# An RWKV attention plus gated FFN kernel on eight cores: the weight loads of the first phase are issued two ahead

## The chip, the cores and the metric

The program runs on the 8 cores of one Trainium2 chip. Each core works on one of the 8 batch elements with a program of its own, and the cores exchange nothing. The metric is the device time in microseconds (us) of the slowest core. TensorE is called PE here, VectorE DVE, ScalarE ACT, GpSimd POOL and SyncE SP, as in the profile.

## The reference

```python
xn = layernorm(x)                                  # x: (8, 4096, 1024) f32
k = xn @ Wk.T ; r = xn @ Wr.T ; v = r              # C = 1024
y = wkv_scan(-exp(time_decay), time_first, k, v)   # recurrence over t = 0..4095
attn = (sigmoid(r) * y) @ Wo.T
gate = xn @ (w_gate / 127).T ; up = xn @ (w_up / 127).T    # H = 3072, int32 weights
ffn  = (silu(gate) * up) @ (w_down / 127).T
out  = x + attn + ffn
```

The recurrence keeps two decaying sums per channel, one of exp(k)·v and one of exp(k). Their quotient, with the present token weighted by exp(time_first), is y.

## The kernel before

The kernel has two phases. In the first one tokens are taken in 16 pieces of 256 (`for ch in range(NC1)`, line 569). For a piece the kernel normalises the tokens (stage_a), transposes them on PE into `xn_fm`, multiplies with the transposed Wk and Wr (stage_b), runs the two scans on DVE (stage_c_scans), forms the denominator (stage_c_stt), inverts it with Ln and Exp on ACT (stage_d), and multiplies the numerator with it on POOL (stage_e, line 551, output `outb`). Results go to DRAM: `xn_s` and `outp_s`. In the second phase (from line 627) tokens are taken in 8 pieces of 512; gate and up (lines 654 and 665), down (line 695) and the attention output (line 707) are multiplied there, from bf16 weights in DRAM.

PE wants the weights transposed, and the inputs hold them untransposed in f32 or int32. The first phase therefore also prepares them, in units. A unit is one 128-row block of a weight:

- a load by a DMA that POOL issues and that casts to bf16, into `pp_in[sl]` (lines 283, 306 and 332). There are two slots; slot 0 is wide enough for a block of w_down, and all of those blocks use slot 0.
- eight PE transposes into `psP` (lines 290 and 313; three times eight for w_down, line 341),
- an ACT copy out of PSUM, to `wkT`, `wrT`, `woT` (line 296) or to `pp_stage[ssl]` (lines 319 and 347),
- for the FFN weights a store by SP from `pp_stage` to `wgu_s` or `wdT_s` (lines 324 and 352).

The 16 units of Wk and Wr run ahead of the loop. The 64 others (8 of Wo, then 48 of w_gate and w_up in turn, then 8 of w_down) are spread over the loop, four after each stage_d (lines 583 to 586).

What sets the order: `Build.op` (line 49) appends every operation to the list of its engine in the order in which the Python code calls it, and each engine works through its own list in order. Waits between engines follow from the resources that an operation reads and writes. A load into slot sl waits for the transposes that last read the slot and for the slot's earlier load:

```python
bd.op("gpsimd", lambda e, ...: e.dma_start(out=pp_in[sl][:, 0:C], in_=src_ap),
      writes=[r_pp_in[sl]], dma_sem=f"d_pp{sl}")
```

Thus each engine has an order of its own, and moving a call in the code moves it only against other calls on the same engine. POOL's list holds, besides the loads, one multiplication of stage_e for each piece. SP's list holds the loads of x, the stores of `xn_s` and `outp_s`, and the stores of the units. Both halves of a w_gate/w_up pair write the same resource `r_wgu_s[hc]` (line 325), so that the second store waits for the first to land.

Of the kernel before, what the change touches and what calls it, by code (L numbers as in the profile page):

```python
# [13 lines left out]
P = 128  # L14
# [109 lines left out]
def build_program(T=4096):  # L124
# [28 lines left out]
    with contextlib.ExitStack() as top:  # L153
# [44 lines left out]
        with contextlib.ExitStack() as ph1:  # L198
# [79 lines left out]
            def pp_mat_unit(src_d, row_cc, dstT, r_dstT, nrowchunks=CC):  # L278
                sl = pp_mat_unit.ctr % 2
                pp_mat_unit.ctr += 1  # L280
                src_ap = dram_ap(src_d, row_cc * P * C, [[C, P], [1, C]])
                bd.op("gpsimd",
                      lambda e, sl=sl, src_ap=src_ap: e.dma_start(
                          out=pp_in[sl][:, 0:C], in_=src_ap),
                      writes=[r_pp_in[sl]], dma_sem=f"d_pp{sl}")

                def tr(e, sl=sl):
                    last = None
                    for cc in range(CC):
                        last = e.transpose(psP[sl][:, cc * P:(cc + 1) * P],  # L290
                                           pp_in[sl][:, cc * P:(cc + 1) * P], ident[:])
                    return last
                bd.op("tensor", tr, reads=[r_pp_in[sl], r_ident], writes=[r_psP[sl]])
                dst3 = dstT[:].rearrange("p (a b) -> p a b", b=C)
                bd.op("scalar",
                      lambda e, sl=sl, row_cc=row_cc: e.copy(
                          dst3[:, :, row_cc * P:(row_cc + 1) * P], psP[sl][:, 0:C]),
                      reads=[r_psP[sl]], writes=[r_dstT])
            pp_mat_unit.ctr = 0

            def pp_wgu_unit(src_d, hc, iu):
                sl = pp_mat_unit.ctr % 2
                pp_mat_unit.ctr += 1
                src_ap = dram_ap(src_d, hc * P * C, [[C, P], [1, C]])
                bd.op("gpsimd",
                      lambda e, sl=sl, src_ap=src_ap: e.dma_start(
                          out=pp_in[sl][:, 0:C], in_=src_ap),
                      writes=[r_pp_in[sl]], dma_sem=f"d_pp{sl}")

                def tr(e, sl=sl):  # L310
                    last = None
                    for cc in range(CC):
                        last = e.transpose(psP[sl][:, cc * P:(cc + 1) * P],  # L313
                                           pp_in[sl][:, cc * P:(cc + 1) * P], ident[:])
                    return last
                bd.op("tensor", tr, reads=[r_pp_in[sl], r_ident], writes=[r_psP[sl]])
                ssl = pp_mat_unit.ctr % 2
                bd.op("scalar",
                      lambda e, sl=sl, ssl=ssl: e.copy(pp_stage[ssl][:], psP[sl][:, 0:C]),  # L319
                      reads=[r_psP[sl]], writes=[r_pp_stage[ssl]])  # L320
                dst = dram_ap(wgu_s, ((hc * 2 + iu) * CC) * P * P,
                              [[P, P], [P * P, CC], [1, P]])
                bd.op("sync",
                      lambda e, ssl=ssl, dst=dst: e.dma_start(out=dst, in_=pp_stage[ssl][:]),
                      reads=[r_pp_stage[ssl]], writes=[r_wgu_s[hc]], dma_sem=f"d_pps{ssl}")

            def pp_wd_unit(dc):
                sl = 0
                pp_mat_unit.ctr += 1
                src_ap = dram_ap(wd_d, dc * P * H, [[H, P], [1, H]])  # L330
                bd.op("gpsimd",
                      lambda e, sl=sl, src_ap=src_ap: e.dma_start(
                          out=pp_in[sl][:, 0:H], in_=src_ap),
                      writes=[r_pp_in[sl]], dma_sem=f"d_pp{sl}")
                for g in range(3):
# [9 lines left out]
                    ssl = (pp_mat_unit.ctr + g) % 2  # L345
# [9 lines left out]
                          dma_sem=f"d_pps{ssl}")  # L355

# [4 lines left out]
            for cc in range(CC):  # L361
                pp_mat_unit(wk_d, cc, wkT, r_wkT)
            for cc in range(CC):
                pp_mat_unit(wr_d, cc, wrT, r_wrT)
# [9 lines left out]
            pp_idx = 0  # L374

# [213 lines left out]
            while pp_idx < len(pp_units):  # L589
                pp_units[pp_idx]()  # L590
                pp_idx += 1
# [170 lines left out]
```

How the kernel before makes its waits and increments, by code:

```python
        def emit(e, wl=wl, fn=fn, sem=sem, inc=inc):  # L77
            for s, v in wl:
                e.wait_ge(self.sems[s], v)
            inst = fn(e)
            inst.then_inc(self.sems[sem], inc)
# [10 lines left out]
        def emit(e, sem=sem, val=val):  # L92
            e.wait_ge(self.sems[sem], val)
```

## Time and profile before

| what | us |
|---|---|
| two executions without a profile | 2022.04 and 2259.77, median 2140.9 |
| the profiled execution | 2017.16 |
| its span, slowest core (core 6) | 2015.6 |
| spans of the eight cores | 2001.3 to 2015.6 |
| PE busy | 1524.5 (76%) |
| DVE busy | 627.7 (31%) |
| ACT busy | 466.8 (23%) |
| POOL busy | 121.7 (6%) |

The span runs from the first to the last instruction of the core; the time around it is the launch. The loop of the first phase ends near 740 us of the span, and the rest is the second phase. In rows of the timeline the first number is the start, the second how long the merged piece took, and what stands in brackets is the idle time ahead of it and what ended it. "POOL DMA" is the time that POOL spends on issuing, not the transfer.

### The profile page before, as it was taken

The page shows a single profiled execution, that of the slowest core. Times are in us where ns is not written, and L with a number is a line of the kernel's source. Part 1 is how long each engine was busy: PE and PEld are TensorE (multiplying, and loading weights), DVE is VectorE, ACT ScalarE, POOL GpSimd, SP SyncE. Part 2 cuts the span into 40 slices and gives each one's busy share as a digit, 9 for nine tenths or more (in the row PEclk, how much of TensorE's full clock was granted, in tenths as well). Part 3 has the DMA queues.
Part 4 walks back from the last instruction along what each step waited for, and adds up shares of the span by engine and source line. Part 5 has one row for each costly group of instructions (what it writes and reads, how often), then busy time and mean ns, then how long its engine had stood idle before and what let it go on. Part 6 is the DMA issues. An engine that isn't in the chain of part 4 may idle for free.

```text
span 2015.6 us, 24823 instructions; the slowest of 8 cores (2001.3 to 2015.6 us)
## 1 busy us (share of the span) xinstructions
PE 1524.5 (76%) x8089; PEld 800.3 (40%) x8192; DVE 627.7 (31%) x1094; ACT 466.8 (23%) x803; POOL 121.7 (6%) x112
## 2 busy tenths in 40 slices
PE   2655564655644219989999999998998998998995
PEld 2544454544543114434434433433433433433431
DVE  0467767768777002102102102202202202201201
ACT  2244545545455312101101101101201200100100
POOL 1011121121211100000000000000000000000000
PEclk9877677787876559999999999999999999999998
DMA  5313554544545777566567567557648638638641
GB/s 95 84 46 81 119 131 103 123 112 110 127 104 109 137 178 156 130 194 166 127 190 174 127 188 169 134 170 186 146 141 203 157 112 222 161 102 223 152 119 59
DMA packets 573612, 280.60 MB, mean 139 GB/s; under 512 B 477232, under 2 KB 526384, under 8 KB 573488
## 3 DMA queue, kind: packets, MB, share of 16 engines
q1 hardware_dynamic: 557744, 237.05, 46.3%
q0 software_dynamic: 15744, 41.95, 10.4%
q8 instruction: 71, 1.16, 0.3%
q14 instruction: 53, 0.43, 0.1%
HBM read 251.70 MB, written 52.43 MB: 151 GB/s over the span
## 4 chain that ended last, share of the span: by engine, by line
PE 71%; DVE 7%; ACT 7%; issue 7%; DMA 6%; DVEq 0%; SPq 0%; ACTq 0%; POOL 0%; POOLq 0%
PE psA L654 17%; PE psB L665 17%; PE psRb L695 10%; PE psR L451 5%; PE psK L451 5%; PE psB L695 4%; PE psA L695 4%; PE psRb L707 3%; DMA pp_in<-wd 3%; ACT S L534 2%; DVE sttb L388 2%; ACT S L530 2%; DVE res L716 1%; PE psB L707 1%; PE psA L707 1%
## 5 line engine op out<-in xcount | busy, mean ns | idle before, releaser
L654 PE MATMUL psA<-xnc,wgu 128*128 128x512 bf16 x1505 | 372.2, 389 | 61.4 <-DVE res L716 30.0
L673 ACT ACTIVATE sil<-psA,cst 128x512 f32<-128x512 f32 x192 | 131.9, 687 | 1035.2 <-PE psA L654 1035.2
L665 PE MATMUL psB<-xnc,wgu 128*128 128x512 bf16 x1504 | 363.5, 382 | 1.9 <-issue 0.2
L678 DVE SCALAR_TENSOR_TENSOR h_sb<-sil,cst,psB 128x512 bf16<-128x512 f32 x192 | 143.6, 748 | 598.1 <-PE psB L665 523.1
L654 PEld LDWEIGHTS psA<-xnc,wgu 128*128 128x128 bf16 x1536 | 152.3, 100 | 249.6 <-issue 75.9
L665 PEld LDWEIGHTS psB<-xnc,wgu 128*128 128x128 bf16 x1536 | 151.7, 99 | 186.0 <-issue 8.4
L695 PE MATMUL psRb<-wdt,h_sb 128*128 128x512 bf16 x752 | 194.3, 377 | 38.5 <-DVE h_sb L678 8.8
L716 DVE TENSOR_TENSOR res<-psRb,x 128x512 f32<-128x512 f32 x32 | 22.1, 692 | 525.4 <-PE psB L707 522.9
L451 PE MATMUL psK<-xn_fm,wkT 128*128 128x256 bf16 x1024 | 148.7, 293 | 3.1 <-ACT xn_fm L433 3.1
L451 PE MATMUL psR<-xn_fm,wrT 128*128 128x256 bf16 x1024 | 142.8, 286 | 7.4 <-ACT S L473 7.4
L695 PEld LDWEIGHTS psRb<-wdt,h_sb 128*128 128x128 bf16 x768 | 61.4, 96 | 171.4 <-issue 125.5
L313 PE MATMUL psP<-identsb,pp_in 128*128 128x128 bf16 x384 | 45.6, 305 | 99.8 <-ACT pp_stage L319 99.6
L451 PEld LDWEIGHTS psK<-xn_fm,wkT 128*128 128x128 bf16 x1024 | 107.6, 106 | 22.2 <-issue 3.6
L426 PE MATMUL psT<-identsb,xn_tok 128*128 128x128 bf16 x256 | 29.8, 308 | 114.3 <-DVE xn_tok L412 114.3
L451 PEld LDWEIGHTS psR<-xn_fm,wrT 128*128 128x128 bf16 x1024 | 104.9, 103 | 25.6 <-issue 8.7
L695 PE MATMUL psA<-wdt,h_sb 128*128 128x512 bf16 x377 | 112.7, 379 | 0.4
L695 PE MATMUL psB<-wdt,h_sb 128*128 128x512 bf16 x376 | 112.5, 379 | 0.4
L494 DVE TENSOR_TENSOR_SCAN zDb<-dv,zDb,S 128x256 f32<-128x256 f32 x128 | 93.1, 727 | 1.1 <-ACT zDb L484 1.1
L502 DVE TENSOR_TENSOR_SCAN zNb<-dv,zNb,S 128x256 f32<-128x256 f32 x128 | 92.8, 725 | 0.0
L551 POOL TENSOR_TENSOR outb<-S 128x2048 bf16<-128x2048 f32 x16 | 72.3, 4520 | 229.9 <-DVE S L544 229.8
L722 POOL DMA_DIRECT2D out<-res x8 | 6.0, 754 | 1277.4 <-DVE res L716 1277.4
L466 DVE TENSOR_TENSOR S<-S,psR 128x512 f32<-128x512 f32 x64 | 43.9, 685 | 118.4 <-PE psR L451 98.1
(58 smaller groups left out, 1076.6 us busy)
## 6 DMA issues: line engine op xcount, KB each, us to landing
wgu<-wgu_s SPq DMA_DIRECT2D x192, 512.0 KB, 4.5
wdt<-wdT_s SPq DMA_DIRECT2D x192, 256.0 KB, 2.8
x_tok<-x SPq DMA_DIRECT2D x16, 1024.0 KB, 6.1
x<-x SPq DMA_DIRECT2D x8, 2048.0 KB, 15.2
out<-res POOLq DMA_DIRECT2D x8, 2048.0 KB, 8.4
wgu_s<-pp_stage SPq DMA_DIRECT2D x48, 256.0 KB, 2.8
xn_s<-xn_fm SPq DMA_DIRECT2D x16, 512.0 KB, 5.7
outp_s<-outb SPq DMA_DIRECT2D x16, 512.0 KB, 5.8
```

The lines of the kernel that those rows point to most:

```text
L313: last = e.transpose(psP[sl][:, cc * P:(cc + 1) * P], pp_in[sl][:, cc * P:(cc + 1) * P], ident[:])
L451: last = e.matmul(psx[pk][:, half * TT1:(half + 1) * TT1], wT[:, cc_i * C + cc_o * P: cc_i * C + (cc_o + 1) * P], xn_fm[sl][:, cc_i * TT1: ...
L466: lambda e, sl=sl, c0=c0, pk=pk: e.tensor_tensor(out=S4[sl][:, c0 * TT1:(c0 + 2) * TT1], in0=S1[sl][:, c0 * TT1:(c0 + 2) * TT1], in1=psR[p ...
L494: lambda e, sl=sl, ol=ol, cc=cc, b0=b0: e.tensor_tensor_scan(out=zDb[sl][:, b0 + 1: b0 + 1 + TT1], data0=bass.AP(dv, cc, [[CC, P], [0, TT1]]),
L502: lambda e, sl=sl, ol=ol, cc=cc, b0=b0: e.tensor_tensor_scan(out=zNb[sl][:, b0 + 1: b0 + 1 + TT1], data0=bass.AP(dv, cc, [[CC, P], [0, TT1]]),
L551: bd.op("gpsimd", lambda e, sl=sl: e.tensor_tensor(out=outb[0][:], in0=S5[sl][:], in1=S6[sl][:], op=ALU.mult), reads=[r_s5[sl][cc] for cc ...
L654: last = e.matmul(psA[pab][:], wgu_t[wsl][:, (iu * CC + cc) * P:(iu * CC + cc + 1) * P], xnc[sl][:, cc * TT2:(cc + 1) * TT2], start=(cc == ...
L665: last = e.matmul(psB[pab][:], wgu_t[wsl][:, (iu * CC + cc) * P:(iu * CC + cc + 1) * P], xnc[sl][:, cc * TT2:(cc + 1) * TT2], start=(cc == ...
L673: lambda e, pab=pab: e.activation(out=sil_b[pab][:], in_=psA[pab][:], func=AF.Silu, scale=cst[:, 3:4]),
L678: lambda e, hc=hc, pab=pab: e.scalar_tensor_tensor(out=h_sb[:, hc * TT2:(hc + 1) * TT2], in0=sil_b[pab][:], scalar=cst[:, 4:5], in1=psB[pa ...
L695: last = e.matmul(bank_t[ts * 2 + dh][:], h_sb[:, hc * TT2 + ts * P: hc * TT2 + (ts + 1) * P], wd_t[wsl][:, dh * 512:(dh + 1) * 512], star ...
L707: last = e.matmul(bank_t[ts * 2 + dh][:], otc[sl][:, hc2 * TT2 + ts * P: hc2 * TT2 + (ts + 1) * P], woT[:, hc2 * C + dh * 512: hc2 * C + ( ...
```

## The change

Each function that makes a unit no longer appends its operations at once. It returns `dma_part` (the load), `cmp_part` (transposes, copy and store) and its slot. A driver, `pp_drip`, appends the compute part of a unit and then the loads of up to two units behind it, if the unit that last used their slot has had its compute part appended. Before the loop the loads of the first two units are appended, and the Wk and Wr units are written in the same pattern. Loads, waits, buffers, transposes, copies and stores are the same in number and kind.

```diff
@@ pp_mat_unit (pp_wgu_unit and pp_wd_unit are cut in two in the same way)
-                bd.op("gpsimd",
-                      lambda e, sl=sl, src_ap=src_ap: e.dma_start(
-                          out=pp_in[sl][:, 0:C], in_=src_ap),
-                      writes=[r_pp_in[sl]], dma_sem=f"d_pp{sl}")
...
+                def dma_part(sl=sl, src_ap=src_ap):
+                    bd.op("gpsimd",
+                          lambda e, sl=sl, src_ap=src_ap: e.dma_start(
+                              out=pp_in[sl][:, 0:C], in_=src_ap),
+                          writes=[r_pp_in[sl]], dma_sem=f"d_pp{sl}")
+
+                def cmp_part(sl=sl, row_cc=row_cc):
...
+                return dma_part, cmp_part, sl
@@ ahead of the loop
-            for cc in range(CC):
-                pp_mat_unit(wk_d, cc, wkT, r_wkT)
-            for cc in range(CC):
-                pp_mat_unit(wr_d, cc, wrT, r_wrT)
+            startup = [pp_mat_unit(wk_d, cc, wkT, r_wkT) for cc in range(CC)]
+            startup += [pp_mat_unit(wr_d, cc, wrT, r_wrT) for cc in range(CC)]
+            startup[0][0]()
+            startup[1][0]()
+            for i, u in enumerate(startup):
+                u[1]()
+                if i + 2 < len(startup):
+                    startup[i + 2][0]()
@@ new functions
+            def pp_can_dma(j, cmp_done):
+                sj = pp_get(j)[2]
+                for i in range(j - 1, -1, -1):
+                    if pp_get(i)[2] == sj:
+                        return i < cmp_done
+                return True
+
+            def pp_drip(n_units):
+                nonlocal pp_idx, pp_dma_idx
+                while pp_idx < n_units:
+                    while pp_dma_idx <= pp_idx:
+                        pp_get(pp_dma_idx)[0]()
+                        pp_dma_idx += 1
+                    pp_get(pp_idx)[1]()
+                    pp_idx += 1
+                    while (pp_dma_idx < min(pp_idx + 2, len(pp_units))
+                           and pp_can_dma(pp_dma_idx, pp_idx)):
+                        pp_get(pp_dma_idx)[0]()
+                        pp_dma_idx += 1
@@ after stage_a_post(1), before the loop
+            while (pp_dma_idx < min(2, len(pp_units))
+                   and pp_can_dma(pp_dma_idx, pp_idx)):
+                pp_get(pp_dma_idx)[0]()
+                pp_dma_idx += 1
@@ in the loop, after stage_d(ch)
-                n_units = (len(pp_units) * (ch + 1)) // NC1
-                while pp_idx < n_units:
-                    pp_units[pp_idx]()
-                    pp_idx += 1
+                pp_drip((len(pp_units) * (ch + 1)) // NC1)
```

What the change moves is seen in each engine's order. On POOL, at the start of the program, up to the second multiplication of stage_e, the order before is (line 283 is a load, 551 the multiplication):

```order
L283 DMA pp_in<-Wk 128x1024 x8
L283 DMA pp_in<-Wr 128x1024 x8
L283 DMA pp_in<-Wo 128x1024 x4
L551 TENSOR_TENSOR outb<-S_0 128x2048
L283 DMA pp_in<-Wo 128x1024 x4
L551 TENSOR_TENSOR outb<-S_1 128x2048
```

And of the changed kernel, at the same place (line 285 is the load, 313 that of w_gate and w_up, 596 the multiplication):

```order
L285 DMA pp_in<-Wk 128x1024 x8
L285 DMA pp_in<-Wr 128x1024 x8
L285 DMA pp_in<-Wo 128x1024 x6
L596 TENSOR_TENSOR outb<-S_0 128x2048
L285 DMA pp_in<-Wo 128x1024 x2
L313 DMA pp_in<-wg 128x1024
L313 DMA pp_in<-wu 128x1024
L596 TENSOR_TENSOR outb<-S_1 128x2048
```

The Wk and Wr loads stand as they stood. From the first multiplication on, two loads that stood behind each multiplication now stand ahead of it; the pattern goes on to the w_down blocks.

On POOL, at the end of the first phase, before (332 is the load of a w_down block):

```order
L551 TENSOR_TENSOR outb<-S_1 128x2048
L332 DMA pp_in<-wd 128x3072 x4
L551 TENSOR_TENSOR outb<-S_0 128x2048
L332 DMA pp_in<-wd 128x3072 x4
L551 TENSOR_TENSOR outb<-S_1 128x2048
```

And of the changed kernel (343 is the load of a w_down block):

```order
L343 DMA pp_in<-wd 128x3072
L596 TENSOR_TENSOR outb<-S_1 128x2048
L343 DMA pp_in<-wd 128x3072 x4
L596 TENSOR_TENSOR outb<-S_0 128x2048
L343 DMA pp_in<-wd 128x3072 x3
L596 TENSOR_TENSOR outb<-S_1 128x2048
```

Here one load moved ahead of each of the first two multiplications, and none ahead of the last. On PE, ACT, DVE and SP every instruction, with the semaphores that it waits for, stands where it stood; only line numbers differ.

## Rows read from the trace of the kernel before

**Rows 1.** The page, busy tenths of each engine in 40 slices of the span.

```profile
PE   2655564655644219989999999998998998998995
...
DVE  0467767768777002102102102202202202201201
```

**Rows 2.** Who waited for whom, whole span: us in total, times, longest us.

```profile
PE psP L313 <- ACT pp_stage L319: 99.6, 12, 8.6
...
PE psP L341 <- DMA pp_in<-wd: 68.4, 8, 9.8
...
PE psP L290 <- DMA pp_in<-Wk: 17.3, 5, 7.7
...
PE psP L290 <- DMA pp_in<-Wr: 15.4, 8, 2.6
```

**Rows 3.** Timeline of POOL, 328 to 366 us, a middle stretch of the loop.

```profile
328.41 4.52 POOL L551 TENSOR_TENSOR outb<-S 128x2048 bf16<-128x2048 f32 x1 [16.33 <-DVE S L544]
332.88 0.59 POOL L306 DMA_DIRECT2D pp_in<-wg  x1
...
347.50 0.53 POOL L306 DMA_DIRECT2D pp_in<-wg  x1 [13.50 <-PE psP L313]
365.56 4.51 POOL L551 TENSOR_TENSOR outb<-S 128x2048 bf16<-128x2048 f32 x1 [16.67 <-DVE S L544]
```

**Rows 4.** Timeline of PE, 345 to 368 us.

```profile
345.90 1.91 PE L313 MATMUL psP<-identsb,pp_in 128*128 128x128 bf16 x16
356.04 1.92 PE L313 MATMUL psP<-identsb,pp_in 128*128 128x128 bf16 x16 [8.22 <-ACT pp_stage L319]
...
367.04 1.03 PE L451 MATMUL psR<-xn_fm,wrT 128*128 128x256 bf16 x8 [0.66 <-ACT S L473]
```

**Rows 5.** Timeline of ACT, 361 to 363 us.

```profile
361.25 1.01 ACT L319 COPY pp_stage<-psP 128x1024 bf16<-128x1024 bf16 x1 [1.79 <-PE psK L451]
362.16 0.60 ACT L461 ACTIVATE S<-psK 128x512 f32<-128x512 f32 x1
```

**Rows 6.** Timeline of DVE, 362 to 375 us.

```profile
362.10 3.25 DVE L544 SCALAR_TENSOR_TENSOR S<-S,euv,zNb 128x256 f32<-128x256 f32 x8
365.26 0.68 DVE L466 TENSOR_TENSOR S<-S,psR 128x512 f32<-128x512 f32 x1
...
374.02 1.48 DVE L388 BATCH_NORM_STATS2 sttb<-x_tok 128x6 f32<-128x512 f32 x2
```

**Rows 7.** Timeline of SP, 355 to 363 us.

```profile
355.75 7.04 SPq L324 DMA_DIRECT2D wgu_s<-pp_stage  x4
362.95 0.47 SPq L380 DMA_DIRECT2D x_tok<-x  x1
```

**Rows 8.** DMA issued at 358.4, 363.0, 370.1, 728.4, 641.6 us; last number: to landing.

```profile
wgu_s<-pp_stage SPq DMA_DIRECT2D x1, 256.0 KB, 2.7
...
x_tok<-x SPq DMA_DIRECT2D x1, 1024.0 KB, 6.0
...
outp_s<-outb SPq DMA_DIRECT2D x1, 512.0 KB, 5.4
...
outp_s<-outb SPq DMA_DIRECT2D x1, 512.0 KB, 5.0
...
wdT_s<-pp_stage SPq DMA_DIRECT2D x1, 256.0 KB, 6.6
```

**Rows 9.** DMA queues, 345 to 356 us: packets, MB, share of 16 engines' time.

```profile
q0 software_dynamic: 288, 0.52, 31.8%
```

**Rows 10.** Timeline of PE, ACT and POOL, 633 to 640 us, the first w_down unit.

```profile
633.72 1.87 PE L341 MATMUL psP<-identsb,pp_in 128*128 128x128 bf16 x16 [5.99 <-DMA pp_in<-wd]
637.98 1.01 PE L341 MATMUL psP<-identsb,pp_in 128*128 128x128 bf16 x8 [2.39 <-ACT pp_stage L347]
...
636.73 1.91 ACT L347 COPY pp_stage<-psP 128x1024 bf16<-128x1024 bf16 x2
...
639.54 0.53 POOL L332 DMA_DIRECT2D pp_in<-wd  x1 [14.90 <-PE psP L341]
```

More of the change, by code:

```diff
@@ L303, in pp_wgu_unit @@
                 pp_mat_unit.ctr += 1
+                ssl = pp_mat_unit.ctr % 2
                 src_ap = dram_ap(src_d, hc * P * C, [[C, P], [1, C]])
[L305 to L311, printed above, removed]
-                    for cc in range(CC):
-                        last = e.transpose(psP[sl][:, cc * P:(cc + 1) * P],
-                                           pp_in[sl][:, cc * P:(cc + 1) * P], ident[:])
-                    return last
@@ L316, in pp_wgu_unit, with dma_part @@
[L316 to L325, printed above, removed]
+                def dma_part(sl=sl, src_ap=src_ap):
+                    bd.op("gpsimd",
+                          lambda e, sl=sl, src_ap=src_ap: e.dma_start(
+                              out=pp_in[sl][:, 0:C], in_=src_ap),
+                          writes=[r_pp_in[sl]], dma_sem=f"d_pp{sl}")
@@ new lines, in cmp_part, with tr @@
+                def cmp_part(sl=sl, ssl=ssl, hc=hc, iu=iu):
+                    def tr(e, sl=sl):
+                        last = None
+                        for cc in range(CC):
+                            last = e.transpose(psP[sl][:, cc * P:(cc + 1) * P],
+                                               pp_in[sl][:, cc * P:(cc + 1) * P], ident[:])
+                        return last
+                    bd.op("tensor", tr, reads=[r_pp_in[sl], r_ident], writes=[r_psP[sl]])
+                    bd.op("scalar",
+                          lambda e, sl=sl, ssl=ssl: e.copy(pp_stage[ssl][:], psP[sl][:, 0:C]),
+                          reads=[r_psP[sl]], writes=[r_pp_stage[ssl]])
+                    dst = dram_ap(wgu_s, ((hc * 2 + iu) * CC) * P * P,
+                                  [[P, P], [P * P, CC], [1, P]])
+                    bd.op("sync",
+                          lambda e, ssl=ssl, dst=dst: e.dma_start(out=dst, in_=pp_stage[ssl][:]),
+                          reads=[r_pp_stage[ssl]], writes=[r_wgu_s[hc]], dma_sem=f"d_pps{ssl}")
@@ L329, in pp_wd_unit, with dma_part, cmp_part @@
                 pp_mat_unit.ctr += 1
+                ctr = pp_mat_unit.ctr
                 src_ap = dram_ap(wd_d, dc * P * H, [[H, P], [1, H]])
[L331 to L335, printed above, removed]
+                def dma_part(sl=sl, src_ap=src_ap):
+                    bd.op("gpsimd",
+                          lambda e, sl=sl, src_ap=src_ap: e.dma_start(
+                              out=pp_in[sl][:, 0:H], in_=src_ap),
+                          writes=[r_pp_in[sl]], dma_sem=f"d_pp{sl}")
+                def cmp_part(sl=sl, dc=dc, ctr=ctr):
+                  for g in range(3):
                     psl = (sl + g) % 2
@@ L374, in build_program, with pp_get @@
             pp_idx = 0
+            pp_dma_idx = 0
+            pp_pairs = []
+            def pp_get(i):
+                while len(pp_pairs) <= i:
+                    pp_pairs.append(pp_units[len(pp_pairs)]())
+                return pp_pairs[i]
+            def pp_can_dma(j, cmp_done):
[16 more added lines that the diff above has]
+                        pp_dma_idx += 1
             def stage_a_dma(ch):
```

33 lines of the change are left out of this document (16 added, 17 removed).

## Prediction, made before the changed kernel had run

> **What bounds the kernel now.** I read the busy tenths first, to see where the change can act. In the last 25 slices PE is at 8 to 10 tenths [rows 1]; that is the second phase, which the change doesn't touch. In the first 15 slices no engine is full: PE stands at 2 to 6, DVE mostly at 6 to 8 [rows 1]. There the engines hand work to each other, and only waits that end last count.
>
> The waits come next. Loads of weights are waited for at two places only: ahead of the loop, 17.3 + 15.4 = 32.7 us (Wk, Wr), and in the w_down units, 68.4 us [rows 2]. For w_gate and w_up there is no such row at all: their transposes (line 313) wait for the ACT copies, 99.6 us [rows 2]. The third view is the order of each engine. It tells what the change can reach: PE, ACT, DVE and SP keep their orders, and on POOL loads pass multiplications of stage_e, never other loads.
>
> **Ahead of the loop: 0.** POOL issued the first two loads and then each load as soon as its slot's transposes were done, for that was the order of its list. The changed code spells the same order out. All 16 loads and their waits are where they were, so the 32.7 us stay. Cost and gain are nothing, from both sides, since there is no moved instruction.
>
> **In the loop, the loads of w_gate, w_up and Wo: 0 gained.** Take the stretch from 328 to 366 us. The multiplication starts at 328.41, the first load follows at 332.88 and its neighbour right behind it [rows 3]. Their transposes start at 345.90 [rows 4]. That is 13 us after the issue, and even the w_down loads, three times as large, are waited for only 68.4 / 8 = 8.6 us each [rows 2]. So both are there 4 us or more before they are wanted. The transposes that come third and fourth start at 356.04 and wait for an ACT copy [rows 4], which stands behind stage_d in ACT's order. Their loads were issued from 347.50 on [rows 3], and the change does not move those: they wait for the transposes of 345.90.
>
> After the change the two loads ahead of 370 us go out when the third and fourth transposes are done. From transposes at 345.90 to the next load at 347.50 it is 1.60 us [rows 3, 4]; so the moved loads go at 356.04 + 1.60 = 357.64 and about 0.9 us later (half of the 1.91 us of sixteen transposes). They are over ten us earlier (before, they came after the multiplication of 365.56 + 4.51 us [rows 3]), and nobody wants them earlier. What is queued behind them on POOL is the multiplication at 365.56, which waits for DVE [rows 3]; the moved loads are issued 7 us before it, so it starts on time.
>
> **What the moved loads collide with: 0 to 1.5 us for a stretch.** Their new place is that of the four stores of the units, 355.75 to 362.79 [rows 7]. The second store was issued at 358.4 and took 2.7 us [rows 8]; it landed at 361.1, and the fourth copy started at 361.25 [rows 5] (the row names PE as the releaser, but `pp_stage` was what was missing). Behind this copy on ACT stands the Exp of stage_b, 362.16 to 362.76 [rows 5], and DVE takes its result at 365.26, coming straight from line 544 [rows 6]. Slack: 365.26 - 362.76 = 2.5 us. If the store takes d longer, the stretch takes max(0, d - 2.5) longer, since the PE group at 367.04 waits for what follows this step [rows 4].
>
> How large is d? The trace has no store to `wgu_s` beside such a load. The near row is a store of twice the size, also of 1024 pieces, that had two w_gate/w_up loads beside it: 5.4 us against 5.0 us for one that had no load beside it [rows 8]. That makes d = 0.4. The far row is a store of the right size issued at 641.6, two us behind a w_down load: 6.6 us [rows 8], so d = 6.6 - 2.7 = 3.9. A w_down load is three times as large and there is one instead of two. I take the near row for w_gate and w_up, d = 0.4, well inside the slack, cost 0. The bounds are 0 and 3.9 - 2.5 = 1.4 us for a stretch. There are 12 stretches with stores (48 stores by four); in 11 of them the moved loads are of w_gate and w_up, in the last it is the first w_down load, where I take the far row: 1.4 us once.
>
> The loads of x stand behind these stores on SP. One is issued at 362.95 [rows 7] and is wanted at 374.02 [rows 6]; with a transfer of 6.0 us [rows 8] there are 5 us left, more than d. Where the loads stood, the store of `outp_s` now has the queues to itself, 5.4 to 5.0 us [rows 8]; nobody in the first phase reads it. Gain 0.
>
> **The w_down units: 0.** The first w_down load passes a multiplication and is issued some ten us earlier. Before, its transposes waited 5.99 us for it and ran at 633.72 [rows 10]. That wait goes. What is late next is ACT: the copy of the first transposes starts at 636.73, when stage_d is done, and the third group, at 637.98, waits for this copy [rows 10]. The next load, at 639.54, waits for the third group, as all three groups read slot 0. So 637.98 stands, and 639.54 with it. The gain is 0; were ACT free, it would be at most 5.99. From there on each load waits for the transposes of the unit before in the same slot (as the one at 639.54 does [rows 10]); two ahead isn't allowed with one slot, and the 68.4 us remain but for that first wait. A wait is added for the multiplication between the fourth and the fifth load: it now stands behind the fifth load, and so behind the fourth unit's transposes, one unit later than before. What waits for it on SP is the store of `outp_s`, and behind that stand the fifth unit's stores. These are due when the fifth load has landed, 8.6 us or so after its issue [rows 2]; the multiplication is done 0.6 + 4.5 = 5.1 us after it [rows 3]. Cost 0; were it late by its whole 4.5 us, the copies behind the stores would be late, not the next load, which waits for transposes alone.
>
> **Sum.** 11 x 0 + 1.4 + 0 = +1.4 us on the profiled execution's 2017.16 us (span 2015.6 and 1.6 around it): 2018.6 us. The median of the two other executions, 2140.9, lies between 2022.04 and 2259.77; my number is for executions like the profiled one and the 2022.04. A measurement can tell about 2% (40 us) from no change.
>
> **A rule against the change.** While the loads of two units ran, the software queue had 31.8% of 11 us, that is 3.5 us of all engines' time [rows 9], and yet the 512 KB store beside it lost only 0.4 us [rows 8]. The 256 KB store beside a w_down load lost 3.9. The Trainium skill, "DMA: Bandwidth & Descriptors", section "Queues, rings and completion order", says that each DMA engine takes its queues in turn, a packet from one and then a packet from the next. By that rule a store made of small pieces gives a turn to the larger pieces of a load again and again, and would be held for most of the load's work. The second row agrees with it, the first hardly.
>
> **Rivals.**
> 1. The stores are held (by equal turns, the rule above). Mechanism: the second store of each stretch shares the DMA engines with the two moved loads and loses their whole 3.5 us [rows 9]; the fourth copy, the Exp, DVE and the PE group at 367.04 follow late. It decides from d = 2.5 on. Price: 11 x (3.5 - 2.5) + 1.4 = 12.4 us, so 2029.6; at d = 3.9 everywhere 12 x 1.4 = 17 us, so 2034. For it: the 6.6 us row. Against: the 5.4 row. To be slower by 2% it would need (40 / 12) + 2.5 = 5.8 us on each store, more than any row has.
> 2. The overlap does what it says: the waits for loads go, 68.4 + 17.3 + 15.4 = 101 us [rows 2], time 1916. For it: they are on the chain. Against: the order of POOL, where 16 + 7 of the loads behind those waits don't move against the transposes that free their slots.
> 3. The first w_down wait is worth its 5.99 us, because the copies could go early: 2012.6. Against: ACT's own order, with stage_d ahead of the copy.
>
> **How the numbers follow.** My case (within 3 us of 2018.6) has 0.78, rival 1 0.16, of which 0.04 is for something worse than it, over 40 us; rival 3 0.04, rival 2 0.02. Range: the two executions near each other are 4.9 us apart; from 2017.2 - 6.0 - 4.9 = 2006 to 2034 + 4.9, and some more for heavier stores, 2045. Faster by over 2%: 0.02, slower 0.04, within 0.94.
>
> **What would show it.** Right: the chain and the waits at w_down and at Wk/Wr keep their sizes, less 6 us of the first; loads at 357.6 and 358.5, ahead of the multiplication; the multiplication still released by DVE; the wait for `psP` at line 313 stays near 100 us; the distance from one multiplication to the next stays 37 us; the first transposes of w_down right behind stage_b, the third group still behind ACT. Rival 1: waits of ACT for stores to `wgu_s` longer by over 2.5 us in each stretch, and this distance longer. The prediction falls if a wait on the weight loads shrinks by more than 6 us, or if the second phase changes at all.

## The result, and the profile after

The change made the kernel slower by half a per cent: the ratio of its time to the time before is 1.005, with a 95% interval of 1.0033 to 1.0066. That is some 10 us. The profiled execution took 2029.89 us after 2017.16. I had forecast no change (+1.4 us) and had set the loss that came as rival 1, at 2029.6 us, with a chance of 0.16. Every ratio here is taken over the executions in which neither half of the chip ran slowed; slowed ones of either kernel took up to 2284 us.

The page of the changed kernel, slowest core (core 7), the span and the busy tenths that answer to [rows 1]:

```profile
span 2028.4 us, 24926 instructions; the slowest of 8 cores (2012.9 to 2028.4 us)
...
PE   2554564654654218999999998998998998998995
...
DVE  0467767767777201102202202202202201201201
```

The second phase looks as before. To see where the first one got longer I cut the span at three places that can be found in every core's timeline: the starts of the second and of the fourteenth multiplication on POOL (between them lie 12 periods of the loop, those with stores to `wgu_s`), and SP's issue of the first load of the second phase (`xnc`, line 631 before). For core 6 of the kernel before these are 181.47, 619.57 and 733.68 us. The table gives the means over the eight cores, from one profiled execution of each kernel; ACT's wait is that for stores to `wgu_s` in the list of waits, also the mean.

| kernel | to the 2nd multiplication | 12 periods | from there to `xnc` | second phase | span | ACT's wait for `wgu_s` |
|---|---|---|---|---|---|---|
| before | 178.0 | 437.9 | 115.0 | 1279.1 | 2010.1 | 42.6 |
| changed | 179.4 | 444.1 | 117.9 | 1279.0 | 2020.3 | 68.1 |

Of the 10.2 us, 6.2 came in the 12 periods and 2.9 in the part with the w_down units; 1.4 came ahead, in a stretch whose length also differs by 1 to 3 us between kernels that have the same program there (the next section shows some). So the loss is small and sits in two places, both with stores beside loads.

The stretch of [rows 3 to 7] in the changed kernel, first POOL's timeline:

```profile
347.48 0.59 POOL L313 DMA_DIRECT2D pp_in<-wg  x1 [14.24 <-PE psP L321]
...
357.58 0.53 POOL L313 DMA_DIRECT2D pp_in<-wg  x1 [8.71 <-PE psP L321]
358.49 0.53 POOL L313 DMA_DIRECT2D pp_in<-wu  x1 [0.38 <-issue]
365.54 4.51 POOL L596 TENSOR_TENSOR outb<-S 128x2048 bf16<-128x2048 f32 x1 [6.53 <-DVE S L589]
```

The moved loads go out at 357.58 and 358.49 (I had worked out 357.64 and 0.9 later), and the multiplication starts at 365.54 on DVE's word, as in [rows 3]. Now ACT and DVE behind it, to be read against [rows 5] and [rows 6]:

```profile
354.67 1.91 ACT L326 COPY pp_stage<-psP 128x1024 bf16<-128x1024 bf16 x2
358.43 1.01 ACT L326 COPY pp_stage<-psP 128x1024 bf16<-128x1024 bf16 x1 [1.85 <-DMA wgu_s<-pp_stage]
365.41 1.01 ACT L326 COPY pp_stage<-psP 128x1024 bf16<-128x1024 bf16 x1 [5.96 <-DMA wgu_s<-pp_stage]
366.32 0.60 ACT L506 ACTIVATE S<-psK 128x512 f32<-128x512 f32 x1
```

```profile
362.08 3.25 DVE L589 SCALAR_TENSOR_TENSOR S<-S,euv,zNb 128x256 f32<-128x256 f32 x8
367.16 0.69 DVE L511 TENSOR_TENSOR S<-S,psR 128x512 f32<-128x512 f32 x1 [1.83 <-ACT S L506]
```

The fourth copy starts at 365.41 where it started at 361.25. Behind it the Exp is late, and DVE, which went straight on before, waits 1.83 us. The store issued at 358.4, in the view of DMA issues of this kernel:

```profile
wgu_s<-pp_stage SPq DMA_DIRECT2D x1, 256.0 KB, 6.9
```

It took 6.9 us instead of the 2.7 of [rows 8]: d = 4.2. With the slack of 2.5 that gives 1.7 us, which is DVE's wait (1.83).

This stretch is one of the heavy ones, so I read the same things in all eleven stretches that lie in the 12 periods (the fourth copy of the twelfth comes behind the fourteenth multiplication), on all eight cores. The second store took 2.8 us in the mean before (2.6 to 3.9) and 5.1 after (4.0 to 7.3), so d is 2.3 in the mean, and above 2.5 in 30 of the 88. By my formula with its slack of 2.5 that would cost only 2.0 us in eleven stretches. But 2.5 was nearly the largest slack of all: before the change it was 1.8 us in the mean, from 0.24 to 2.56. The smallest on core 6, 0.41 us (the Exp ends at 545.96, DVE takes the result at 546.38), ACT and then DVE:

```profile
545.36 0.60 ACT L461 ACTIVATE S<-psK 128x512 f32<-128x512 f32 x1
546.38 0.68 DVE L466 TENSOR_TENSOR S<-S,psR 128x512 f32<-128x512 f32 x1
```

With each stretch's own d and slack the formula gives 6.7 us, or 8.7 if 0.24 us is taken off each slack, which stands between the Exp's end and DVE's start even where DVE waits. DVE's waits for this Exp add up to 7.4 us in the mean of the cores (0.1 before), beside the 6.2 us by which the periods grew.

The w_down load, moved to 620.59, did the same to the last stretch with such stores. ACT and PE there, on the same core:

```profile
621.73 1.01 ACT L326 COPY pp_stage<-psP 128x1024 bf16<-128x1024 bf16 x1 [2.14 <-DMA wgu_s<-pp_stage]
630.72 1.01 ACT L326 COPY pp_stage<-psP 128x1024 bf16<-128x1024 bf16 x1 [7.98 <-DMA wgu_s<-pp_stage]
```

```profile
632.37 1.03 PE L496 MATMUL psK<-xn_fm,wkT 128*128 128x256 bf16 x8 [2.66 <-ACT S L506]
634.25 1.62 PE L496 MATMUL psR<-xn_fm,wrT 128*128 128x256 bf16 x8 [0.84 <-ACT S L518]
...
642.03 1.06 PE L354 MATMUL psP<-identsb,pp_in 128*128 128x128 bf16 x16
652.44 1.01 PE L354 MATMUL psP<-identsb,pp_in 128*128 128x128 bf16 x8 [9.36 <-ACT pp_stage L360]
```

PE, which had no wait in stage_b of this piece before, waits 2.66 and 0.84 us. DVE waits 4.48 us there on this core, and 3.7 in the mean of the eight, where it waited for nothing before. The two lines below show the step of the w_down units, which answers to [rows 10]: the first transposes no longer wait for their load, and the third group still waits for ACT. The early load was worth nothing there.

Last, the waits of the whole span that answer to [rows 2], on core 7:

```profile
PE psP L321 <- ACT pp_stage L326: 100.0, 12, 8.6
...
PE psP L354 <- DMA pp_in<-wd: 64.0, 7, 9.8
...
ACT pp_stage L326 <- DMA wgu_s<-pp_stage: 61.6, 19, 8.0
...
PE psP L293 <- DMA pp_in<-Wk: 16.2, 7, 5.0
...
PE psP L293 <- DMA pp_in<-Wr: 14.5, 8, 2.4
```

Seven waits for w_down loads are left of eight, and those ahead of the loop are what they were.

### The profile page after: what moved, and what is told of

It reads as the page before. It is cut to its first block, busy times and chain, and to the rows that moved or that the text cites. A ratio compares the mean times of both kernels' runs of the same rounds, so it can differ in the third digit from the quotient of the medians.

```text
span 2028.4 us, 24926 instructions; the slowest of 8 cores (2012.9 to 2028.4 us)
## 1 busy us (share of the span) xinstructions
PE 1534.4 (76%) x8192; PEld 799.6 (39%) x8192; DVE 630.1 (31%) x1094; ACT 467.2 (23%) x803; POOL 122.3 (6%) x112
## 4 chain that ended last, share of the span: by engine, by line
PE 70%; DMA 10%; DVE 7%; issue 6%; ACT 6%; DVEq 0%; SPq 0%; ACTq 0%; POOL 0%; POOLq 0%
PE psA L698 17%; PE psB L709 17%; PE psRb L739 10%; PE psR L496 5%; PE psK L496 4%; PE psB L739 4%; PE psA L739 4%; PE psRb L751 3%; DMA pp_in<-wd 3%; DMA wgu_s<-pp_stage 2%; DVE sttb L433 2%; ACT S L579 2%; DVE res L760 1%; PE psB L751 1%; PE psA L751 1%
## 5 line engine op out<-in xcount | busy, mean ns | idle before, releaser
L496 PE MATMUL psR<-xn_fm,wrT 128*128 128x256 bf16 x1024 | 144.1, 287 | 11.6 <-ACT S L518 11.5
L739 PE MATMUL psA<-wdt,h_sb 128*128 128x512 bf16 x384 | 114.2, 379 | 0.0
L739 PE MATMUL psB<-wdt,h_sb 128*128 128x512 bf16 x384 | 114.2, 379 | 0.0
L321 PEld LDWEIGHTS psP<-identsb,pp_in 128*128 128x128 bf16 x384 | 39.0, 141 | 105.9 <-issue 104.9
```

The source lines that it names most:

```text
L321: last = e.transpose(psP[sl][:, cc * P:(cc + 1) * P], pp_in[sl][:, cc * P:(cc + 1) * P], ident[:])
L496: last = e.matmul(psx[pk][:, half * TT1:(half + 1) * TT1], wT[:, cc_i * C + cc_o * P: cc_i * C + (cc_o + 1) * P], xn_fm[sl][:, cc_i * TT1: ...
L739: last = e.matmul(bank_t[ts * 2 + dh][:], h_sb[:, hc * TT2 + ts * P: hc * TT2 + (ts + 1) * P], wd_t[wsl][:, dh * 512:(dh + 1) * 512], star ...
```

## Experiments

Three theories. A: the moved loads hold the second store of a piece on the DMA engines, and the fourth ACT copy waits for it. B: it is GpSimd's work of issuing at the new place that disturbs DVE or ACT. C: it is POOL's order itself. D and E came later, for the w_down part: D, that the multiplication behind the fifth w_down load costs the 2.9 us, E, that they are scatter. The places that the expectations name are those of the table above, and each result is told by these sections too, since a ratio near 1 has an interval of 0.2 to 0.4%.

**1. The stores of a pair don't wait for each other.** On top of the changed kernel (e1), and on top of the kernel before as its control (e2):

```diff
-        r_wgu_s = [Res(f"wgu_s{hc}") for hc in range(HC)]
+        r_wgu_s = [[Res(f"wgu_s{hc}_{iu}") for iu in range(2)] for hc in range(HC)]
...
-                          reads=[r_pp_stage[ssl]], writes=[r_wgu_s[hc]], dma_sem=f"d_pps{ssl}")
+                          reads=[r_pp_stage[ssl]], writes=[r_wgu_s[hc][iu]], dma_sem=f"d_pps{ssl}")
...
-                          reads=[r_wgu_s[hc]], writes=[r_wgu[wsl]], dma_sem=f"d_wgu{wsl}")
+                          reads=r_wgu_s[hc], writes=[r_wgu[wsl]], dma_sem=f"d_wgu{wsl}")
```

> The changed kernel with one edit: the w_gate and the w_up store of a pair write resources of their own, so the second store no longer waits for the first to land. Theory A (the moved loads hold the second store on the DMA engines, the fourth ACT copy waits for it): the second store goes out about 1.0 us after the first, ahead of the loads' packets, and lands in about 2.6 to 3.0 us instead of 6.8; the wait of ACT for stores to wgu_s falls from 61.6 to under 35 us and the ratio to the kernel before falls from 1.005 to 0.998 to 1.001. Theory B (GpSimd's issuing at the new place disturbs DVE or ACT through the memory they share) and theory C (POOL's order itself, a multiplication or load held by a wait that is now ahead of it): loads and POOL's order are the changed kernel's, so 1.005 stays.

> The kernel before with the same edit (a resource for each store of a pair). Control for the run above: the stores had 2.5 us of slack already, so the edit is worth little by itself: theory A expects 0.998 to 1.000 (at most the stretches in which the fourth copy stood on the path, 1 us each, 12 us in all as an outer bound), theories B and C say nothing of it. If it comes out near 0.995, then the edit gains by itself and the run above does not show that the collision was cured.

Measured: e1 1.0034 (1.0005 to 1.0063), e2 1.000 (0.997 to 1.003). In the traces:

| kernel | to the 2nd multiplication | 12 periods | to `xnc` | second phase | ACT's wait for `wgu_s` |
|---|---|---|---|---|---|
| e1, changed + own resources | 181.4 | 438.6 | 116.8 | 1280.5 | 34.2 |
| e2, before + own resources | 179.9 | 438.2 | 116.4 | 1279.1 | 32.8 |

The periods are cured (444.1 to 438.6, with the loads where the change puts them), which speaks for A and against B and C. The ratio isn't: 1.0034 lies between my two numbers, and its interval excludes neither the full cure's upper end (1.001) nor the changed kernel's 1.005. What e1 has over e2 in its trace is 1.5 us ahead of the second multiplication and 1.4 in the second phase, in code that this edit doesn't touch; I can't tell these from scatter. Alone this pair would not decide. (DVE's waits for the late Exp are 0 in e1, where the changed kernel has 7.4 us.)

**2. The loads stay early in POOL's order, but wait a little.** On top of the changed kernel, e3 (shown): the loads that go beyond a piece wait for its fourth ACT copy, by a resource that each load's op reads; e11: for its third, with `r_pp_stage[1]` in the third line.

```diff
...
+                gate = Res("gate")
+                if n_units <= 56:
+                    gate.writer = r_pp_stage[0].writer
+                while (pp_dma_idx < min(pp_idx + 2, len(pp_units))
+                       and pp_can_dma(pp_dma_idx, pp_idx)):
+                    pp_get(pp_dma_idx)[0]([gate])
+                    pp_dma_idx += 1
```

> The changed kernel, but the two loads issued ahead at the end of a piece wait in addition for the fourth ACT copy (pieces up to the one before the w_down units). POOL's order is the changed kernel's; the loads go out 3 to 4 us later, when the second store has landed. Theory A: second store back to 2.7 us, ratio 0.999 to 1.001. Theory B: the same issuing work in nearly the same place, beside the same DVE and ACT work, 1.004 to 1.005. Theory C: same order with a wait more, 1.005 or above.

> The changed kernel with the two loads at a piece's end waiting for the third ACT copy instead of the fourth: they go out some 2 us later than in the changed kernel, just behind the second store instead of just ahead of it. Theory A sharpened (a store is held when load packets flow before its own do; a store issued first gets through): the second store keeps about 2.7 to 3.5 us, the 12 periods come back to 438 to 440 us (444 in the changed kernel), w_down part 115, ratio 0.999 to 1.002. If any overlap were enough to hold the store (equal turns of the queues from the first packet on), the load's packets would still start before the store has landed and the periods would stay above 441 us.

Measured: e3 0.9997 (0.9976 to 1.0018), e11 1.0001 (0.9975 to 1.0027). Periods 438.0 and 438.6 us, w_down part 114.5 and 114.2, ACT's wait 42.2 and 40.9: in every section the kernel before. POOL and ACT of e11, the same stretch (core 3):

```profile
360.28 0.53 POOL L313 DMA_DIRECT2D pp_in<-wg  x1 [11.51 <-PE psK L503]
360.83 0.53 POOL L313 DMA_DIRECT2D pp_in<-wu  x1
365.70 4.53 POOL L603 TENSOR_TENSOR outb<-S 128x2048 bf16<-128x2048 f32 x1 [4.34 <-DVE S L596]
```

```profile
358.61 1.01 ACT L326 COPY pp_stage<-psP 128x1024 bf16<-128x1024 bf16 x1 [1.86 <-DMA wgu_s<-pp_stage]
361.51 1.01 ACT L326 COPY pp_stage<-psP 128x1024 bf16<-128x1024 bf16 x1 [1.89 <-DMA wgu_s<-pp_stage]
```

(The row names PE as what ended POOL's wait; the semaphore that this kernel adds is ACT's.) The loads are issued 2.7 us later than in the changed kernel, still ahead of the multiplication, and the fourth copy is back at 361.5. This is the run that decides: POOL's order is the changed kernel's to the last row, GpSimd issues the same loads, and 2.7 us of delay take the loss away. C is out. B, which has no reason to end at just this point and found none of the loss in e1, is left without support.

What e11 doesn't show is that a store issued ahead of a load gets through beside it. The queues of core 3 for 361 to 362, 362 to 363 and 363 to 364 (packets, MB, share of 16 engines' time; q0 carries the loads, q1 the stores):

```profile
q1 hardware_dynamic: 752, 0.19, 72.7%
```

```profile
q1 hardware_dynamic: 2, 0.00, 0.2%
```

```profile
q0 software_dynamic: 18, 0.04, 74.8%
```

The load's first packets come 3.0 us after its issue, when the second store has landed. So it is in 84 of the 88 stretches of the eight cores. The delay took the overlap away altogether, and the two readings that the expectation sets against each other, order and any overlap, both give this result.

**3. The kernel before with two loads more.** Nothing of the program is moved; from the third to the fourteenth piece (`ch` 2 to 13) two further loads are issued where the change puts its own, into buffers that nobody reads.

```diff
...
+                if 2 <= ch <= 13:
+                    for k in range(2):
+                        gate = Res("gate")
+                        gate.writer = r_psP[k].writer
+                        src = dram_ap((wg_d, wu_d)[k], (ch % HC) * P * C, [[C, P], [1, C]])
+                        bd.op("gpsimd",
+                              lambda e, k=k, src=src: e.dma_start(out=dm[k][:], in_=src),
+                              reads=[gate], writes=[r_dm[k]], dma_sem=f"d_dm{k}")
```

> The kernel before with its own order and loads, and in the 12 pieces that store w_gate and w_up two more loads of the same size into buffers that nobody reads, issued where the change puts its loads (after the third and fourth transposes). Theory A: the second store is held as in the changed kernel, the time rises to 1.003 to 1.005 although no load of the program has moved. Theory B: 1.003 to 1.005 as well, since GpSimd issues there too. Theory C: no wait of the program has moved, 1.000.

Measured: 1.0008 (0.9988 to 1.0028), under the 1.003 that theory A asked for; by the ratio alone it would be C. The sections say why not: the 12 periods are 444.9 us, longer than the changed kernel's 444.1, and ACT's wait is 66.1. The loads cost their 7 us with no load of the program moved, and DVE's waits for the late Exp are 7.4 us as in the changed kernel. What hides it in the total is the end of the program. There GpSimd has a DRAIN, for which the others wait in the closing barrier. First of the kernel before, then of this one (ns):

```profile
L153 POOLq DRAIN  x1: 7255/7255/7255, 2008.1 to 2008.1; - x1
```

```profile
L153 POOLq DRAIN  x1: 1538/1538/1538, 2024.5 to 2024.5; - x1
```

That is 5.7 us off at the end, 7.0 on in the loop; the second phase in its table row is 1274.3 instead of 1279.1, 4.8 less. (The list of waits puts 7.4 and 1.7 us down to PE's sequencer; PE's own drain was long done, at 1993.8 of 2015.6 us before.) The DRAIN took 7.3 us in all eleven programs here in which GpSimd issues 88 DMAs, and 0.8 to 1.5 us in the three in which it issues more, 104 in e8 and e10 and 112 in e4. Why isn't known. So a program with two loads more is shorter at its end, and the ratio of e4 alone proves nothing; its sections do.

**4. The w_down loads aren't issued early.** The changed kernel, with `pp_can_dma` false from unit 56 on.

```diff
             def pp_can_dma(j, cmp_done):
+                if j >= 56:
+                    return False
                 sj = pp_get(j)[2]
```

> The changed kernel, but no w_down load is issued ahead (the other loads are). Theory A (the moved loads hold the second store of each piece): the 12 periods of the loop stay 6 us longer in the mean over the cores (444 instead of 438 us from the second to the fourteenth multiplication), while the piece with the w_down units goes back from 117.9 to about 115.0 us, since the w_down load was the heaviest of the moved ones; ratio 1.002 to 1.004, 3 us below the changed kernel. Rival D (the w_down stretch got longer because the multiplication on POOL moved behind the fifth w_down load): it goes back too, as the order is restored, but then the last copy ahead of it should not have waited for a store. Rival E (scatter between executions): it stays near 118 or moves at random.

Measured: 1.0015 (0.9995 to 1.0036); periods 444.0 us, w_down part 114.4, where 444 and 115.0 were expected; the ratio is a little under the 1.002 that was expected. The loss has two separate parts, then: 6 us from the w_gate and w_up loads, some 3 us (117.9 after 115.0, or 114.4 here) from the one w_down load. D is out by e3 and e11: these keep the multiplication behind the fifth w_down load and have 114.5 and 114.2. As to E, the w_down part is 116.4 us in e2, which has no early w_down load, so programs differ by 1.4 us without it. DVE's wait for the late Exp in this stretch is the firmer sign: 3.7 us in the changed kernel, 0 in the kernel before, e1, e3, e5 and e11.

**5. What limits the w_down units, and what the change is worth there.** Both slots wide, w_down units taking turns, on the kernel before (e6) and on the changed one (e7):

```diff
-                     E1(nc.sbuf_tensor("pp_in1", [P, C], BF16))]
+                     E1(nc.sbuf_tensor("pp_in1", [P, H], BF16))]
...
             def pp_wd_unit(dc):
-                sl = 0
+                sl = dc % 2
```

> The kernel before with both slots wide and the w_down units taking them in turn. It tells whether the wait for the w_down loads (68 us) is one slot's doing. My account: a unit goes from 12.2 us to what the DMA engines need, about 5.1 + 3 x 1.2 = 8.7 us, 7 x 3.5 = 24 us off: ratio 0.987 to 0.991. Rival: the w_down wait is hidden behind the last two pieces' other work or is bandwidth already, 0.997 to 1.000.

> The changed kernel with both slots wide: here the loads two ahead can act on the w_down units as they were written to. Theory A: the same gain as in the kernel before with two slots, and the same loss of 6 us in the loop on top, and in the piece ahead of the w_down units two w_down loads beside the stores instead of one, 1 to 4 us more: 0.991 to 0.996. If issuing ahead has a use of its own (rival), it comes out at or below the kernel before with two slots.

Measured: e6 0.9937 (0.9909 to 0.9966), e7 0.9964 (0.9939 to 0.9989). The w_down part is 99.8 us in e6 (115.0 before) and 106.4 in e7, less of a gain than the 24 us that I expected. Who waits in e6, core 3:

```profile
ACT pp_stage L347 <- DMA wdT_s<-pp_stage: 46.6, 14, 7.0
```

With the loads off the path the copies wait for the stores, and these are held by the next w_down load: the mechanism of this document, now in the kernel without the change. (Two of its cores, 2 and 3, have 450 to 451 us in the 12 periods where the six others have 437.4 to 439.7. I have no cause for this.) Issuing ahead makes it worse, as expected: in e7 the longest wait for a store to `wgu_s` is 10.7 us on core 1 (9.2 to 11.5 on the eight), beside two w_down loads.

So a further pair takes the waits for stores away as well: four staging buffers in turn, and a resource for each store of `wgu_s` and `wdT_s`; e9 on e6, e12 on e7.

> The kernel before with two wide slots, four staging buffers and a resource for each store, so that no ACT copy waits for a store of its own unit pair. In the two-slot kernel the w_down part was 99.8 us and its copies waited for stores held by w_down loads. Expected: w_down part 85 to 92 us, periods 437 to 438 us, ratio 0.986 to 0.990. Rival: the DMA engines' work is the bound there, part stays at 97 or more.

> The changed kernel with the same two wide slots, four staging buffers and a resource for each store: the change on top of a kernel in which a held store delays nobody. Theory A: the loss of 6 us in the loop and the longer w_down part vanish; time equal to its partner without the change within 0.1% (0.986 to 0.990), or up to 5 us better, as two w_down loads are there early. If the loop is still 6 us longer, the held store was not the way by which the change cost time.

Measured: e9 0.9846 (0.9806 to 0.9886), e12 0.9841 (0.9804 to 0.9877). Periods 438.5 and 439.2 us, w_down part 83.5 and 83.4, a little less than the 85 to 92 that I had expected. The change is worth nothing and costs nothing here, 0.7 us in the loop at most, though the moved loads are where the change puts them and a second store still takes up to 6.1 us (3.6 in the mean): where nobody waits for a store soon, holding it is free. This agrees with the way by which the time was lost.

**6. A version that beats both.** All 64 units of one size: each w_down block is cut into three units of 1024 columns, so that there are 80 like units, five after each piece. First with two load slots (e8), then with five (e10); both with four staging buffers, own resources for the stores, and the loads where the kernel before has them.

```diff
-            def pp_wd_unit(dc):
+            def pp_wd_unit(dc, g):
...
+                src_ap = dram_ap(wd_d, dc * P * H + g * C, [[H, P], [1, C]])
...
             for dc in range(CC):
-                pp_units.append(lambda dc=dc: pp_wd_unit(dc))
+                for g in range(3):
+                    pp_units.append(lambda dc=dc, g=g: pp_wd_unit(dc, g))
```

> The kernel before with the w_down blocks cut into three units each of the size of the others, 80 like units, five after each piece, a resource for each store and four staging buffers. Loads stay in the order of the kernel before. My account of the first phase: a period gets about 2 us longer by the fifth unit (14 x 2 = 28), and the w_down tail of 60 us and more goes: ratio 0.980 to 0.990. Rival (the loop's periods lose more than the tail gives, since the fifth unit stands on ACT's and PE's path ahead of stage_b): 0.995 or above.

> 80 like units, five for each piece, with five load slots of 1024 columns and four staging buffers. In the two-slot version of it a period took 43 us, since the fifth transposes waited for a load that could go out only after the third (4.8 us of wait and the PE clock back at the lower level). With five slots all loads of a piece go out behind the multiplication. Expected: period 38 to 39 us, the time ahead of the loop some 10 us shorter (five loads in flight), ratio 0.980 to 0.990. Rival: five loads together do not land in the 12 us before they are wanted, 1.000 or above.

Measured: e8 1.0134 (1.0096 to 1.0172), a miss. The w_down tail went (71.0 us from the fourteenth multiplication to `xnc`), but the 12 periods took 517.5 us, 43 each instead of 36.5. PE in one of them, core 0:

```profile
384.81 1.92 PE L313 MATMUL psP<-identsb,pp_in 128*128 128x128 bf16 x16 [8.22 <-ACT pp_stage L319]
391.56 1.01 PE L313 MATMUL psP<-identsb,pp_in 128*128 128x128 bf16 x8 [4.83 <-DMA pp_in<-wg]
```

I had priced the fifth unit by its transposes and its copy, and not by its load. With two slots that load can go out only after the third transposes, so it lands in the middle of PE's path to stage_b; in the kernel before, four units and two slots just fit. With five slots: e10 0.9814 (0.9766 to 0.9862). Its sections are 166.3, 450.1 and 61.6 us. A period is 37.5 us, the w_down part has half its length, and the start of the program is 12 us shorter, since five loads of Wk and Wr are in flight instead of two. The fastest two-slot version (e12) and this one have overlapping intervals. In e10's profile two of the eight cores took 1983 us and the six others 1948 to 1956; the two had a mean granted clock of 0.888 and 0.890 against 0.898 to 0.904:

```profile
core 4: 1983.5 us, clock 0.888
core 5: 1983.1 us, clock 0.890
core 6: 1954.8 us, clock 0.903
```

On core 4 the stretch from 900 to 1200 us had 0.88 of the full clock and core 0 had 0.98 there. Why isn't known; the time of the slowest core hides 30 us of the gain.

## Why the prediction was right or wrong

Right, step by step:

- Ahead of the loop 0: the waits for Wk and Wr are 16.2 and 14.5 us after 17.3 and 15.4.
- The moved loads were not wanted earlier: nothing in the loop got shorter, and the waits of the transposes for the copies are 100.0 us after 99.6.
- POOL's order harmless: the multiplications start on DVE's word, and e3 and e11 keep the order at no cost.
- The path and the formula max(0, d - slack): in the stretch shown d was 4.2 and DVE waited 1.83 us, 1.7 by the formula.
- The wait for the first w_down load goes and ACT is late next, gain 0: the third group waited 9.36 us for the copy.
- The multiplication behind the fifth w_down load costs nothing (114.5 and 114.2 us in e3 and e11).

Wrong: the term "I take the near row for w_gate and w_up, d = 0.4", and with it "well inside the slack, cost 0". It measured 4.2 in the stretch shown and 2.3 in the mean, and the slack that it was set against, 2.5 us from a single stretch, is 1.8 us in the mean and 0.24 at the least. A d of 2.3 everywhere, set against 2.5, would still have cost nothing. The 12 periods lost 6.2 us in the mean and not 0. The term of the w_down load, 1.4 us, was too small as well: the w_down part grew by 2.9 us and DVE waited 3.7 us there, since the copy (7.98 us on core 7) waited longer than the 1.79 of [rows 5] plus the 3.9 of the far row, 5.7 us.

The price of rival 1, 12.4 us, came near the 10.2 us of the means, with the same mechanism at the same place; that the numbers meet is in part luck. It took d = 3.5 and a slack of 2.5, 1.0 us for a stretch, where d = 2.3 and 1.8 gave 0.6; it had 1.4 for the w_down load instead of 2.9; and 1.4 of the 10.2 us lie ahead of the loop, where it says nothing. Its sign, ACT's waits longer by over 2.5 us in each stretch, didn't come either: they grew by 25.5 us over twelve stretches (42.6 to 68.1), 2.1 each. The chances were wrong more than the sum: two rows stood for the one quantity, ten times apart, and I gave 0.78 to the near one for its likeness in the loads.

Why the near row misled: first, it was one of the lighter of its kind. On core 6 the twelve stores to `outp_s` beside two w_gate/w_up loads took 5.1 to 7.1 us, 5.9 in the mean, so d is 0.9 even there and up to 2.1. Second, the order of the first packets was another. The store of 370.15 was issued 0.13 us behind its first neighbour load (370.02), but in the trace its packets start 0.9 us after the issue and those of the load 1.7 us. The queues of the kernel before for 371 to 372 and 372 to 373:

```profile
q1 hardware_dynamic: 370, 0.19, 71.7%
q0 software_dynamic: 10, 0.02, 29.7%
```

```profile
q0 software_dynamic: 38, 0.08, 58.8%
q1 hardware_dynamic: 96, 0.05, 24.4%
```

The store had a third of its packets through before the load began; from then on both queues moved, and the store more slowly. The moved loads are issued 0.8 us ahead of the second store, and their packets start 1.2 us after the issue. The queues of the changed kernel for three successive microseconds, 360 to 361, 361 to 362 and 362 to 363:

```profile
q0 software_dynamic: 85, 0.17, 96.2%
q1 hardware_dynamic: 1, 0.00, 0.2%
```

```profile
q1 hardware_dynamic: 877, 0.22, 99.7%
q0 software_dynamic: 29, 0.03, 19.9%
```

```profile
q0 software_dynamic: 97, 0.20, 103.8%
q1 hardware_dynamic: 121, 0.03, 13.4%
```

The first load moves alone, then stores have the engines nearly to themselves in one block, then the second load. The view counts 1040 packets for such a store (1024 pieces of 256 bytes and 16 of 4), so at least 41 of it come after 363 (877 + 121 + 1 are 999, and the third store, issued at 359.5, may have some of these). The end is the work of few engines: from 365 to 366 the stores have 59 packets in 6.6% of 16 engines' time, about that of one engine, and the second store lands at 365.3. That these engines had taken the second load first is likely, but the views don't number them. Nor do the rows say why the store didn't move from 359 to 360, when the load had 41.0% of the time and the store no packet.

That the DMA engines change between queues is what the Trainium skill states in "DMA: Bandwidth & Descriptors", section "Queues, rings and completion order": an engine takes its queues in turn and drains a whole packet of descriptors, typically about 9 to 17 and at most 64, before it changes. The rows show larger blocks than the typical one: 877 packets in one microsecond are 55 for each of 16 engines, under the largest; whether that was one turn can't be read from them.

What is shown, then: the second store beside the moved loads is held by 1.2 to 4.6 us, and with the overlap gone (e11) or the store sent earlier (e1) the loss is gone. That the order of the first packets, rather than the size of the store or its pieces, made the near row light is my reading; e11 can't show it, since its loads don't overlap the second store.

What stays open: the 1.4 us ahead of the second multiplication (scatter, as far as I can see), the ratio of e1, the short DRAIN in e4, e8 and e10, and the two slow cores of e6 and e10.

## What to carry to other kernels

A load that is hidden anyway gains nothing by being issued earlier, but it moves to other neighbours: look up which transfers run at its new place, and who waits for each of them within how many microseconds. If a short store with a waiter runs there, issue the load behind the store, be it by a wait on something that is ready two or three microseconds later; or give the waiter a buffer more. And when one row prices a cost and one stretch gives the slack, read both in all the stretches first: here the cost was 0.1 to 2.1 us in rows of one kind, and the slack 0.24 to 2.56 us in stretches of one loop. When two rows stand ten times apart, the choice between them needs a reason that a row shows.

## What the runs showed of the hardware that was not expected

- A 256 KB store that takes 2.7 us takes 6.9 us when two loads of 512 KB (in f32 or int32, cast to bf16) are issued 0.8 us ahead and 0.1 us behind it; over 88 such stretches it is 5.1 us in the mean, 4.0 to 7.3. Where it is issued some 1.8 us ahead of them it takes 2.8 us (e11), and the loads' packets start only when it has landed.
- From the issue to the first packet it was 0.9 us for the stores that SP issues. For the casting loads that GpSimd issues it was 1.2 us in the changed kernel, 1.7 in the kernel before and 3.0 in e11, in the stretches shown.
- GpSimd's DRAIN in the closing barrier took 7.3 us in the eleven programs in which it issues 88 DMAs and 0.8 to 1.5 us in the three with 104 or 112 (e4, e8, e10). The difference is 0.3% of the time, as much as the effect in the loop, so a ratio of two programs near 1 should be checked against this part of the trace.
